# Both 16-head attentions: the order of steps written out as a plan, with four buffers of exponentials, merged score matmuls for the maxima, and a changed tail

### Which function is being tuned?

```python
def _L0_attn_ref(x, Wq, Wk, Wv, Wo, bo):        # x: 2 x 1024 x 128, 16 heads of 8, causal
    scores = jnp.einsum('bhqd,bhkd->bhqk', q, k)
    scores = jnp.where(causal, scores, -jnp.inf)
    attn = jax.nn.softmax(scores / np.sqrt(HD), axis=-1)
    ctx = jnp.einsum('bhqk,bhkd->bhqd', attn, v)
    return ctx @ Wo + bo

def _forward(hs, ...):                           # second layer part: 16 heads of 4, not causal, then 8 experts
    scores = jnp.einsum('bhsk,bhtk->bhst', Q[..., :KPH], K) / math.sqrt(KPH)
    attn = jax.nn.softmax(scores, axis=-1)
    ao = jnp.einsum('bhst,bhtv->bhsv', attn, V)
    mla_out = ao @ o_w + o_b
    ...

x = L0_attn_x
x = _layernorm(x + _L0_attn_ref(x, ...), axis=-1)
x = _layernorm(x + _L0_ffn_ref(x, ...), axis=-1)
x = _layernorm(x + _L1_attn_ref(x, ...), axis=-1)
x = _layernorm(x + _L1_ffn_ref(x, ...), axis=-1)
```

### Which lines change?

- The sorted list is replaced by two strings, `PLAN0` and `PLAN1`: each letter takes the next step of its kind (k keys and queries, m max, t top, s score, w weigh, o out, r reciprocal, i inverse, l the late steps).
- `RING` goes from three to four; in the first attention the fourth buffer lies in the still unused expert weights.
- A max tile of several heads is one matmul over several heads' keys instead of one per head. 8 tiles of the first attention had four matmuls of 128 columns, 16 tiles had two of 256.
- The top step starts with one matmul of the identity with the queries already in `qp`, ahead of its wait for the maxima, in place of two matmuls behind it.
- In the first attention `late` goes from 3 to 2, and the four filling matmuls of "sums" stay only for the last job.
- The loads for later phases are issued one at each max step instead of all at once.

```diff
--- before.py
+++ after.py
@@ -358,59 +358,45 @@
         return self.causal and BANK * x + self.keys(c, x) == self.q0 + P * c + P
 
 
-def attention_steps(jobs, late):
-
-
-    timed, made, last = [], set(), len(jobs) - 1
...
-    timed += [(last + 1.1, weigh) for weigh in lagging] + [(last + 1.5, ("out", last, 0))]
+def attention_steps(jobs, late, plan):
+
+
+    made, keys, last = set(), [], len(jobs) - 1
     for n, job in enumerate(jobs):
-        count = len(job.maxima)
-        timed += [(n - 1 + MAX_FROM + (MAX_TO - MAX_FROM) * (i + 0.5) / count, ("max", n, i)) for i in range(count)]
-        timed.append((n - 1 + TOP_AT, ("top", n, 0)))
-        for x in job.halves:
-            if (job.g, x) not in made:
-                made.add((job.g, x))
-                timed.append((n - 2 + KEYS_AT + 0.1 * x, ("keys", job.g, x)))
-        timed.append((n - 2 + KEYS_AT + 0.25, ("queries", n, 0)))
-
-
-        if n <= last - late:
-            timed += [(n + 2 + RECIPROCAL_AT, ("reciprocal", n, 0)), (n + INVERSE_AT, ("inverse", n, 0))]
-        else:
-            timed += [(n + at, (kind, n, 0)) for kind, at in (("sums", 1.6), ("spread", 1.7), ("pack", 1.8))]
-    return [s for _, s in sorted(timed, key=lambda x: x[0])]
-
-
-MAX_FROM, MAX_TO, TOP_AT, KEYS_AT, RECIPROCAL_AT, INVERSE_AT = -0.3, 0.7, 0.8, 0.0, 0.1, 2.6
-LAG = 2
+        keys += [("keys", job.g, x) for x in job.halves if (job.g, x) not in made] + [("queries", n, 0)]
+        made |= {(job.g, x) for x in job.halves}
+    spread, packed = range(last + 1 - late), range(last + 1 - late, last + 1)
+    streams = {
+        "k": keys,
+        "m": [("max", n, i) for n, job in enumerate(jobs) for i in range(len(job.maxima))],
+        "t": [("top", n, 0) for n in range(last + 1)],
+        "s": [("score", n, i) for n, job in enumerate(jobs) for i in range(len(job.tiles))],
+        "w": [("weigh", n, c) for n, job in enumerate(jobs) for c in job.chunks],
+        "o": [("out", n, 0) for n in range(last + 1)],
+        "r": [("reciprocal", n, 0) for n in spread],
+        "i": [("inverse", n, 0) for n in spread],
+        "l": [(kind, n, 0) for n in packed for kind in ("sums", "spread", "pack")],
+    }
+    ahead = {letter: iter(steps) for letter, steps in streams.items()}
+    steps = [next(ahead[letter]) for letter in plan.replace(" ", "")]
+    assert len(steps) == sum(len(x) for x in streams.values())
+    return steps
+
+
 WORK_STEPS = ("max", "top", "keys", "queries", "inverse", "sums", "spread", "pack")
 WORK, TILES = 4, 3
-RING, OUTPUTS = 3, 4
-
-
-def attention_phase(nc, K, hb, tag, jobs, scale, late, ahead=(), clear=False):
+RING, OUTPUTS = 4, 4
+
+
+def attention_phase(nc, K, hb, tag, jobs, scale, late, plan, ahead=(), clear=False, spare=None):
 
     ph = Phase(nc, tag)
     kpad, qp, v, rr = hb.kpad, hb.qp, hb.v, hb.rr
     widest = max(job.qw for job in jobs)
     kc = [ph.sb(f"kc{i}", [P, BANK], F32R) for i in range(2)]
-    pr = [ph.sb(f"pr{i}", [P, HG, widest]) for i in range(RING)]
+    pr = [ph.sb(f"pr{i}", [P, HG, widest]) for i in range(RING - (spare is not None))]
+    if spare is not None:
+        pr.append(spare)
     mx = ph.sb("mx", [P, 2, CB, 2, HG])
     oe = [ph.sb(f"oe{i}", [P, widest]) for i in range(OUTPUTS)]
     inv = [ph.sb(f"inv{i}", [P, widest]) for i in range(2)]
@@ -426,12 +412,12 @@
     s_step = ph.sem("vector_step")
     s_mx = ph.sem("half_maxima")
     s_st, s_p, s_pv, s_oe = (ph.sem(x) for x in ("scores", "exp_done", "weighed", "outputs_read"))
-    s_dn, s_rd, s_rr, s_ct = (ph.sem(x) for x in (
-        "denominators_spread", "reciprocals", "reciprocals_back", "context"))
+    s_dn = [ph.sem(f"denominators_spread{i}") for i in range(2)]
+    s_rd, s_rr, s_ct = (ph.sem(x) for x in ("reciprocals", "reciprocals_back", "context"))
     s_ctc = [ph.sem(f"context_packed{i}") for i in range(2)]
     s_ahead = ph.sem("ahead")
 
-    steps, last = attention_steps(jobs, late), len(jobs) - 1
+    steps, last = attention_steps(jobs, late, plan), len(jobs) - 1
     work = {s: banks.place(n) for n, s in enumerate(s for s in steps if s[0] in WORK_STEPS)}
     tile_no = {s[1:]: n for n, s in enumerate(s for s in steps if s[0] == "score")}
     chunk_no = {s[1:]: n for n, s in enumerate(s for s in steps if s[0] == "weigh")}
@@ -452,6 +438,7 @@
 
         @block.sync
         def _(sp):
+            loads = list(ahead)
             for kind, n, i in steps:
                 if kind == "keys" and keys_no[n, i] >= DIRECT:
 
@@ -467,7 +454,8 @@
                     qw = jobs[n].qw
                     sp.wait_ge(s_oe, n + 1)
                     sp.dma_start(dn[:, n % 2, 0:qw // 32],
-                                 oe[n % OUTPUTS][ONE::32, 0:qw].rearrange("j (a f) -> j a f", a=32)).then_inc(s_dn, 16)
+                                 oe[n % OUTPUTS][ONE::32, 0:qw].rearrange("j (a f) -> j a f", a=32))\
+                      .then_inc(s_dn[n % 2], 16)
                 if kind == "reciprocal":
                     qw = jobs[n].qw
                     sp.wait_ge(s_rd, n + 1)
@@ -476,9 +464,9 @@
                     for part in range(2):
                         sp.dma_start(rr[ONE + part::32, 0:qw].bitcast(F32).rearrange("j (a f) -> j a f", a=32),
                                      rh[:, part, 0:qw // 32].bitcast(F32)).then_inc(s_rr, 16)
-                if kind == "out" and n == 0:
-                    for dst, src in ahead:
-                        sp.dma_start(dst, src).then_inc(s_ahead, 16)
+                if kind == "max" and n and loads:
+                    dst, src = loads.pop(0)
+                    sp.dma_start(dst, src).then_inc(s_ahead, 16)
                 if kind == "inverse":
 
                     job = jobs[n]
@@ -617,7 +605,7 @@
                                           mx[:, n % 2, 0:job.qw // P, 1, :], ALU.min).then_inc(s_mx, 1)
                 if kind == "reciprocal":
                     f = jobs[n].qw // 32
-                    dve.wait_ge(s_dn, 16 * (n + 1))
+                    dve.wait_ge(s_dn[n % 2], 16 * (n // 2 + 1))
                     dve.reciprocal(rd[:, 0:f], dn[:, n % 2, 0:f]).then_inc(s_step, 1)
                     if n:
                         dve.wait_ge(s_rr, 32 * n)
@@ -640,16 +628,18 @@
                 if kind in ("queries", "top"):
                     job, w = jobs[n], banks.claim(pe, work[s])
                     a = slice(job.q0, job.q0 + job.qw)
-                    if kind == "top" and len(job.halves) == 2:
-                        pairs += 1
-                        pe.wait_ge(s_mx, pairs)
-                    elif kind == "top":
-                        for unit in range(max(0, len(job.maxima) - WORK), len(job.maxima)):
-                            banks.read(pe, work["max", n, unit])
-                    pe.matmul(w[:, 0:job.qw], hb.pick[:, 2, job.g], hb.hi[1][:, a], start=True, stop=False)
-                    last_pass = pe.matmul(w[:, 0:job.qw], hb.pick[:, 3, job.g], hb.lo[1][:, a], start=False,
-                                          stop=kind == "queries")
-                    if kind == "top":
+                    if kind == "queries":
+                        pe.matmul(w[:, 0:job.qw], hb.pick[:, 2, job.g], hb.hi[1][:, a], start=True, stop=False)
+                        last_pass = pe.matmul(w[:, 0:job.qw], hb.pick[:, 3, job.g], hb.lo[1][:, a], start=False,
+                                              stop=True)
+                    else:
+                        pe.matmul(w[:, 0:job.qw], K.identr[:], qp[:, job.g, a], start=True, stop=False)
+                        if len(job.halves) == 2:
+                            pairs += 1
+                            pe.wait_ge(s_mx, pairs)
+                        else:
+                            for unit in range(max(0, len(job.maxima) - WORK), len(job.maxima)):
+                                banks.read(pe, work["max", n, unit])
 
                         for c in range(job.qw // P):
                             last_pass = pe.matmul(w[:, P * c:P * c + P], hb.mz[:, n % 2, c, :], K.identr[:], start=False,
@@ -665,11 +655,10 @@
                         banks.read(pe, work["queries", n, 0])
                         for y in job.halves:
                             pe.wait_ge(s_kd[keys_no[job.g, y]], HG if keys_no[job.g, y] < DIRECT else 16 * HG)
-                    for h in range(heads):
-                        q = job.q0 + P * c
-                        last = pe.matmul(w[:, keys * h:keys * h + keys], qp[:, job.g, q:q + P],
-                                         kpad[:, job.g, j + h, BANK * x:BANK * x + keys], start=True, stop=True)
-                    last.then_inc(banks.full[work[s][0]], 1)
+                    q = job.q0 + P * c
+                    pe.matmul(w[:, 0:heads * keys], qp[:, job.g, q:q + P],
+                              kpad[:, job.g, j:j + heads, BANK * x:BANK * x + keys], start=True, stop=True)\
+                      .then_inc(banks.full[work[s][0]], 1)
                 if kind == "score":
```

(34 more changed lines are left out.)

### What did one profiled run look like?

The page is one execution under the profiler, slowest core; times in us unless marked ns, Lnnn a source line. Parts: engine busy times, 40 slices in busy tenths (PEclk is TensorE's granted clock), DMA queues, the critical chain, the costliest instruction groups (busy, mean ns, idle before and its releaser), DMA issues. The chain is left out here.

```text
span 469.2 us, 7516 instructions; the slowest of 8 cores (464.7 to 469.2 us)
## 1 busy us (share of the span) xinstructions
PE 410.8 (88%) x2555; PEld 252.5 (54%) x2555; DVE 282.2 (60%) x736; ACT 244.3 (52%) x473; POOL 92.2 (20%) x136
## 2 busy tenths in 40 slices
PE   4879999999999998677899996978899889997992
PEld 2446556555545554344666563855564455544892
DVE  2379986869536611538777701645678978572533
ACT  1336475757677662533566773547384342324453
POOL 5181001121212421200000001304001475310000
PEclk9999999999999999998899999889799998999797
DMA  5101030100000000001116100972525000000000
GB/s 138 48 23 46 18 72 11 38 7 3 8 3 7 8 7 1 0 1 40 44 26 168 51 5 0 281 221 46 134 46 134 1 2 0 2 0 2 0 1 11
DMA packets 25721, 19.45 MB, mean 41 GB/s; under 512 B 11380, under 2 KB 22452, under 8 KB 25300
## 3 DMA queue, kind: packets, MB, share of 16 engines
q1 hardware_dynamic: 25252, 17.81, 14.9%
q0 software_dynamic: 432, 1.18, 0.8%
HBM read 11.75 MB, written 1.18 MB: 28 GB/s over the span
## 5 line engine op out<-in xcount | busy, mean ns | idle before, releaser
L551 ACT ACTIVATE attn_pr<-psum 128x512 f32<-128x512 f32 (+1 forms) x216 | 112.6, 587 | 50.0 <-PE psum L682 49.8
L610 DVE TENSOR_REDUCE attn_mx<-psum 128x1 f32<-128x512 f32 x128 | 82.7, 685 | 18.2 <-PE psum L670 17.7
L670 PE MATMUL psum<-kpad,qp 128*128 128x512 f32 (+3 forms) x256 | 87.6, 397 | 6.4 <-ACT qp L541 2.2
L682 PE MATMUL psum<-qp,kpad 128*128 128x256 f32 (+3 forms) x320 | 79.8, 336 | 1.8 <-ACT attn_pr L551 1.3
L606 DVE CUSTOM_DVE_ANT_0 psum<-psum,maskq_sb 128x128 f32<-128x128 f32 (+3 forms) x128 | 59.2, 520 | 28.1 <-PE psum L670 27.9
L670 PEld LDWEIGHTS psum<-kpad,qp 128*128 128x128 f32 x256 | 44.4, 192 | 47.0 <-issue 30.2
L682 PEld LDWEIGHTS psum<-qp,kpad 128*128 128x128 f32 x320 | 52.8, 190 | 23.9 <-ACT attn_pr L551 14.1
L695 PE MATMUL psum<-attn_pr,v 128*32 128x256 f32 (+3 forms) x640 | 61.3, 455 | 0.4 <-POOL attn_pr L508 0.2
L130 PE MATMUL psum<-maskq_sb 128*128 128x512 bf16 (+1 forms) x124 | 32.7, 417 | 6.0 <-PEq L67 3.9
L508 POOL TENSOR_SCALAR_AFFINE_SELECT attn_pr<-attn_pr 128x512 f32<-128x512 f32 x32 | 20.3, 634 | 81.4 <-ACT attn_pr L551 81.4
L1289 ACT ACTIVATE attn_p<-psum 128x512 f32<-128x512 f32 (+3 forms) x40 | 17.8, 468 | 31.0 <-PE psum L1405 30.9
(11 more groups left out here) (186 smaller groups left out, 635.6 us busy)
## 6 DMA issues: line engine op xcount, KB each, us to landing
ex_w<-in_w SPq DMA_DIRECT2D x44, 128.0 KB, 3.1
kpad<-attn_kc SPq DMA_DIRECT2D x52, 64.0 KB, 2.0
pick<-in_pick POOLq DMA_DIRECT2D x1, 1024.0 KB
attn_qa<-attn_qa SPq DMA_DIRECT2D x2, 512.0 KB, 4.2
attn_kb<-attn_ka SPq DMA_DIRECT2D x2, 512.0 KB, 4.6
attn_values<-attn_vs SPq DMA_DIRECT2D x2, 512.0 KB, 3.8
ex_w<-attn_values SPq DMA_DIRECT2D x2, 512.0 KB
ex_w<-in_x SPq DMA_DIRECT2D x2, 256.0 KB, 3.9
```

The source lines that it names most:

```text
L551: act.activation(pr[chunk_no[n, c] % RING][:, j:j + heads, a:a + w], tiles[at % TILES][:, 0:heads * w].rearrange("p (j q) -> p j q", q=w), ...
L610: last_read = dve.reduce_max(dst, w[:, 0:heads * keys].rearrange("p (j k) -> p j k", j=heads), AX.X, negate=True)
L670: last = pe.matmul(w[:, keys * h:keys * h + keys], qp[:, job.g, q:q + P], kpad[:, job.g, j + h, BANK * x:BANK * x + keys], start=True, sto ...
L682: last = pe.matmul(tiles[at % TILES][:, job.at(c, h)], kpad[:, job.g, j + h, P * c:P * c + P], qp[:, job.g, job.q0 + a:job.q0 + job.qw], s ...
```

### How long did it take before?

| | us |
|---|---|
| median of 3 runs (lowest, highest) | 470.8 (470.08, 480.93) |
| the profiled execution, span of its slowest core | 469.2 |
| spans of the eight cores | 464.7 to 469.2 |
| PE busy / DVE busy / ACT busy / POOL busy | 410.8 / 282.2 / 244.3 / 92.2 |

### Did it help?

Change in run time: -7.9%.

The changed kernel takes 435.1 us (433.8 to 435.4) against 470.8 us (470.1 to 475.2) for the kernel before on the same chip: a ratio of 0.921, 95% interval 0.916 to 0.926, so about 37 us less. The forecast was 457 us, 447 to 466.

What follows compares the result with a forecast made beforehand. PE was taken as the limit, except at the DVE-held start. About 10 us of shed work plus 7 to 11 us from the order made 19 us gross, cut to 13 to 14 us: 457 us, range 447 to 466.

Steps and rivals of the forecast that it cites:

- faster by over 2%: Whole kernel: the predicted side of the outcome, chance 0.72, against 0.24 within 2% and 0.04 slower.
- PE sets the pace, and what PE sheds comes off the end: Both attentions except the DVE-held start: PE never rests, so shed work shortens the kernel unless DVE or ACT becomes the limit.
- about 10 with the late job and its fill: Work PE sheds: fills 1 us three times, one late job 2.7, tops 2.2, merged max tiles 2 us.
- The fills counted as pure cost, 1 us each: Late jobs: dropping four filling matmuls of 512 columns saves an estimated 1 us per job, three times.
- The order as a second term of 7 to 11 us: Weighs in runs of two to four chunks: some 45 fewer changes at 0.15 to 0.25 us each, 7 to 11 us.
- Nothing else in the order: The order's gain was sized only by fewer changes after weighs, 7 to 11 us; no other order term was sized.
- A third taken off because VectorE is already 78% busy: DVE busy in the steady part and setting the start: about two thirds of 19 us gross kept, 13 to 14 us.
- Runs of weighs that starve ScalarE and VectorE, 474 us: Some 30 runs outlast score and max banks, TensorE then waits half a microsecond each, eating the gain; no separate chance given.

### Why was the prediction wrong?

The main cause of the measured outcome is the order of the steps. With the new code and only the old order put back the kernel took 474.4 us; with the new order it takes 435.1 us. Three parts of the order add up to that, taken one after the other:

- Putting maxima, keys, tops, reciprocals and inverses where the new plan has them against the scores, with weighs at their old places: 474.4 to 461.6 us, 12.8 us.
- Moving the weighs (and with them the copies of the finished jobs and the late steps) to their new places, but almost all one at a time: 461.6 to 449.8 us, 11.8 us. Most of it lies at the end of the first attention: from the fifth finished job to the end it took 37.7 us on the middle core and then 30.4 us.
- Letting the weighs stand side by side, 22 and 15 runs in place of 45 and 28: 449.8 to 435.1 us, 14.7 us, or 0.41 us per run.

The parts aren't independent: grouping the weighs over the old places of the maxima alone brought 20.6 us (474.4 to 453.8 us).

Not all of the 39 us is time that PE gains from the order by itself. With the old order on the new code PE's clock fell to half near the end of the first attention, behind waits of 2.11 and 1.27 us. With three late jobs and the filling matmuls put back the clock stayed full there, and the part behind the fifth finished job took 36.8 to 37.8 us in place of 39.7 to 40.9.

Point by point:

- *The side of the outcome, faster by over 2%*: right.
- *PE sets the pace, and what PE sheds comes off the end.* In the steady parts it did, under both orders. The four steady jobs of the first attention took 89.7 in place of 91.0 us under the old order, and 77.6 in place of 79.7 us under the new one. But under the old order the end of that attention then took 3 us or so longer, and with merged matmuls, a shorter top, fewer fills and one late job less the kernel stood at 474.4 us against 473.0 us before the change. Under the new order the merged matmuls, the shorter top and the dropped fills are worth 4 to 5 us (435.1 against 439.8 us with them put back). The prediction gave them some 6, and about 10 with the late job and its fill; that last part wasn't isolated under the new order.
- *The fills counted as pure cost, 1 us each.* Under the old order they weren't in the first attention. Without them PE stood idle 1.27 us for a job's outputs and the granted clock fell to 0.60 of full in the stretch behind it. With only the fills put back the clock stayed at 1.00 and the last part of the first attention took 36.9 us in place of 41.1, the kernel 474.5 us in place of 476.8 us (the intervals of the two overlap). In the second attention the fill was pure cost, 0.9 us between its first and last finished job, and under the new order the end of the first attention was no slower without the fills (29.2 against 29.4 us). The Trainium skill (TensorE: Matmul & The Clock Gate, What's actually happening) says that activity releases the throttle; the traces agree, with stretches at 0.50 to 0.69 behind these waits and at 1.00 with the wait filled, where 0.50 is 1.2 GHz and 1.00 is 2.4 GHz.
- *The order as a second term of 7 to 11 us, 45 changes at 0.15 to 0.25 us.* This is the step that failed. The kind of cost was right, its size was not: opening 36 runs again cost 14.7 us, 0.41 us each. The two plans have 39 runs fewer than the old order and not 45, so at that price the grouping is worth 16 us. The rows of the kernel before had 0.2 us of the price. A max or score group of 512 columns costs 0.23 us among its like, 0.33 us ahead of a weigh (the prediction took this for the cost behind one) and 0.34 us behind it, which is 0.2 us together above the work. The weigh's own part stands only in the trace after: a lone weigh of 256 columns costs 0.56 us where one in a run of four costs 0.465 us, another 0.13 us per further run. In the steady parts of the two attentions a run cost 0.35 us; the last 0.06 us of the 0.41 came at their starts and ends and was not isolated.
- *Nothing else in the order.* The sum had no term for when maxima and weighs come, and this failed too. The runs above put it at 12.8 and 11.8 us, together more than the grouping. Part of it is seen as waits and a slow clock: with the weighs at their old places PE stood 2.38 us for the reciprocals' transfer and then took 1.94 us for matmuls that take 1.08 us at full clock. How the rest comes about was not shown.
- *A third taken off because VectorE is already 78% busy.* Wrong. VectorE went to 36.61 of 40 us in the same stretch, 92%, and the attention got faster all the same: the four steady jobs took 77.6 us in place of 91.0. VectorE was not a limit at 78%.
- *Runs of weighs that starve ScalarE and VectorE, 474 us.* Didn't come. ScalarE's busy time between 60 and 100 us rose from 27.30 to 29.81 us.

Together: 19 us of gross gain forecast and cut to 14, where the order alone brought 39 us over the same code.

### What carries over to other kernels?

On an engine that is busy all the time, look at the distances between starts, not at busy time: here the same kind of matmul cost 0.23 us among its like and 0.33 us next to another kind, and putting work of one kind side by side was worth 15 us with no instruction less. Price the places of steps as well as their number: when an in-order engine's steps come against those of its partners was worth another 25 us. Before work that only fills a wait is dropped, check what the clock does behind that wait: under one order here the dropped fills cost 4 us at the end of a phase, under the other nothing.

### What was unexpected of the hardware?

A change between a column-tiled f32 matmul (the weighs) and a full-array one on rounded f32 (the scores) costs about 0.1 us on the way in and 0.1 us on the way out, and lone groups take some 0.1 us more each than groups in a run (0.56 against 0.465 us); in steady stretches it came to 0.35 us per run, over a whole kernel to 0.41. And an idle time of TensorE of only 1.27 us, in a stretch in which it was busy 2.73 of 4 us, was followed by a clock of 0.60 of full in the next 4 us, so that one weigh of 512 columns took 1.94 us. With the wait filled the clock stayed at 1.00 on that core up to 188 us, close to the end of the attention.
